# Filler bytes between SBUF tensors, and the router's selection spread over other ring steps, in a three-layer fp32 program

## The edit

Three filler tensors are added (56 and twice 8 floats per partition), two tensors of the attention are allocated later, and no instruction reads or writes the fillers. By sizes, modulo 512 bytes, `t_xn_hi` stays at 128; `f_w_hi`, `f_a_hi` and the attention's tensors ahead of its filler go from 384 to 96; `a_v` and `a_wv` go to 128; `m_yn_hi` goes from 352 to 96. `choose` is cut in two (`compare`, `choose`) and called at shared steps 1 and 2 for the first batch and 3 and 4 for the second, where both halves of a batch ran in one step (1, then 2). The turn moves from step 3 to step 5, the spreading from steps 4 to 7 to steps 6 and 7, with two banks in each. The low part of the second up tile moves from the end of the mixer's block to the beginning of the last block on GpSimd.

```diff
@@ mixer_block, gpsimd
-            pool.wait_ge(f.up_hi, 2)
-            low(pool, f, At(1), 1).then_inc(f.up_lo, 1)
@@ ffn_block
-    TURN_AT, SPREAD_AT = 3, 4
+    TURN_AT, SPREAD_AT = 5, 6
@@ gpsimd
+            lo(At(1), 1, up_hi, up_lo)
             pool.wait_ge(gw_copied, 2)
@@ scalar
-                if at.r is None and 0 <= at.phase - SPREAD_AT - 1 < 4:
+                if at.r is None and 0 <= at.phase - SPREAD_AT - 1 < 2:
                     keep_spread(at.phase - SPREAD_AT - 1)
...
             def keep_spread(n):
-                act.wait_ge(spread, n + 1)
-                act.activation(r.comb[:, 2 * n + 1:2 * n + 3, :],
-                               GBK[(SPREAD_AT + n) % 2][:, :].rearrange("p (a s) -> p a s", a=2), ACT.Copy).then_inc(spread_read, 1)
+                for v, bank in enumerate((GBK[(SPREAD_AT + n) % 2], UBK[(SPREAD_AT + n) % 2])):
+                    act.wait_ge(spread, 2 * n + v + 1)
+                    first = 4 * n + 2 * v + 1
+                    act.activation(r.comb[:, first:first + 2, :], bank[:, :].rearrange("p (a s) -> p a s", a=2),
+                                   ACT.Copy).then_inc(spread_read, 1)
@@ vector
-                if at.r is None and at.phase in (1, 2):
-                    choose(at.phase - 1)
+                if at.r is None and at.phase in (1, 3):
+                    compare(at.phase // 2)
+                if at.r is None and at.phase in (2, 4):
+                    choose(at.phase // 2 - 1)
...
-            def choose(b):
+            def compare(b):
...
                 c.link(dve.tensor_tensor(r.eq[:, :, :], r.eq[:, :, :], r.ltri[:, :, :], ALU.mult))
+
+            def choose(b):
+                pj = bc(r.prob[:, b, :].rearrange("p (a j) -> p a j", a=1), 1, EXPERTS)
+                pe_ = bc(r.prob[:, b, :].rearrange("p (e a) -> p e a", a=1), 2, EXPERTS)
                 c.link(dve.tensor_tensor(r.gt[:, :, :], pj, pe_, ALU.is_gt))
@@ tensor, gate(at)
-                if at.r is None and 0 <= at.phase - SPREAD_AT - 2 < 4:
-                    pe.wait_ge(spread_read, at.phase - SPREAD_AT - 1)
+                if at.r is None and 0 <= at.phase - SPREAD_AT - 2 < 2:
+                    pe.wait_ge(spread_read, 2 * (at.phase - SPREAD_AT - 2) + 1)
@@ up(at)
+                if at.r is None and 0 <= at.phase - SPREAD_AT - 2 < 2:
+                    pe.wait_ge(spread_read, 2 * (at.phase - SPREAD_AT - 2) + 2)
@@ spread_weights(n)
-                for v in range(2):
-                    out = GBK[(SPREAD_AT + n) % 2][:, v * TOK:(v + 1) * TOK]
-                    pe.matmul(out, r.sel[:, 2 * n + v, :], r.combT_hi[:, :], start=True, stop=False)
-                    mm = pe.matmul(out, r.sel[:, 2 * n + v, :], r.combT_lo[:, :], start=False, stop=True)
-                mm.then_inc(spread, 1)
+                pe.wait_ge(act_lo, SPREAD_AT + n + 1)
+                for v, bank in enumerate((GBK[(SPREAD_AT + n) % 2], UBK[(SPREAD_AT + n) % 2])):
+                    for h in range(2):
+                        out, which = bank[:, h * TOK:(h + 1) * TOK], r.sel[:, 4 * n + 2 * v + h, :]
+                        pe.matmul(out, which, r.combT_hi[:, :], start=True, stop=False)
+                        mm = pe.matmul(out, which, r.combT_lo[:, :], start=False, stop=True)
+                    mm.then_inc(spread, 1)
@@ program, SBUF tensors
         t.mix_rstd = sb("mix_rstd", [P, BATCH])
+        t.apart = sb("apart", [P, 56])
...
-            a.v_hi = sb("v_hi", [P, KD, 2 * HD], F32R)
-            a.v_lo = sb("v_lo", [P, KD, 2 * HD], F32R)
             a.q_all = sb("q_all", [P, BATCH, 2 * KVH, SEQ])
...
             a.wk_lo = sb("wk_lo", [P, KC, HD], F32R)
+            a.apart = sb("apart", [P, 8])
+            a.v_hi = sb("v_hi", [P, KD, 2 * HD], F32R)
+            a.v_lo = sb("v_lo", [P, KD, 2 * HD], F32R)
             a.wv_hi = sb("wv_hi", [P, KC, 2, HD], F32R)
...
             m.mt = sb("mt", [P, HALF])
+            m.apart = sb("apart", [P, 8])
             m.yn_hi = sb("yn_hi", [P, 2, TOK], F32R)
```

More of the change, by code:

```diff
@@ L1896, in body @@
                     turn_weights()
-                if at.r is None and 0 <= at.phase - SPREAD_AT < 4:
+                if at.r is None and 0 <= at.phase - SPREAD_AT < 2:
                     spread_weights(at.phase - SPREAD_AT)
```

## The computation

```python
x = x + xattn(layernorm(x), ctx, mask, Wq, Wk, Wv, Wo)      # 16 heads, 2048 context rows
x = x + ssm(layernorm(x), in_proj_w, conv_w, ..., out_proj_w)  # 64 heads, inner width 4096
x = x + ffn(layernorm(x), gate_w, w1, w2, shared_w1, shared_w2)

def ffn(x, gate_w, w1, w2, shared_w1, shared_w2):            # E = 16, I = 704, TOP_K = 6
    shared_out = silu_and_mul(xf @ shared_w1.T) @ shared_w2.T
    probs = softmax(xf @ gate_w.T)
    routing_weights, selected = top_k(probs, TOP_K)
    combine = zeros((T, E)).at[arange(T)[:, None], selected].add(routing_weights)
    gate_up = einsum('th,eoh->teo', xf, w1)
    act = silu_and_mul(gate_up)
    moe_out = einsum('te,tei,ehi->th', combine, act, w2)
    return moe_out + shared_out
```

## The kernel as it stood

| | |
|---|---|
| median of 3 executions | 2070.77 us |
| the profiled execution, own time | 2071.78 us |
| its span in the profile | 2070.1 us |
| TensorE busy | 1969.8 us (95%) |
| VectorE busy | 1252.6 us (61%) |
| ScalarE busy | 901.6 us (44%) |
| GpSimd busy | 868.7 us (42%) |
| mean granted TensorE clock | 0.979 of full |
| HBM read | 251.14 MB, 122 GB/s over the span |

### Its profile

The page is one execution under the profiler, slowest core; times in us unless marked ns, Lnnn a source line. Parts: engine busy times, 40 slices in busy tenths (PEclk is TensorE's granted clock), DMA queues, the critical chain, the costliest instruction groups (busy, mean ns, idle before and its releaser), DMA issues. The chain is left out here.

```text
span 2070.1 us, 35272 instructions
## 1 busy us (share of the span) xinstructions
PE 1969.8 (95%) x13422; PEld 1819.6 (88%) x13422; DVE 1252.6 (61%) x2235; ACT 901.6 (44%) x1369; POOL 868.7 (42%) x445
## 2 busy tenths in 40 slices
PE   7999999699999974999999988999999999999998
PEld 7989989588998964899999888999999999999998
DVE  5354443445344345787887786666666666666664
ACT  4343443334344343555555534444444444444442
POOL 0011111011112111556556544666666666666664
PEclk9999999899999996999999989999999999999999
DMA  7301111210111104454488278989899899899980
GB/s 218 98 31 41 37 44 44 81 53 31 42 36 38 40 21 121 128 148 142 138 193 196 68 152 165 181 180 197 179 185 199 179 190 187 175 188 190 182 179 21
DMA packets 335205, 254.56 MB, mean 123 GB/s; under 512 B 52244, under 2 KB 325718, under 8 KB 335032
## 3 DMA queue, kind: packets, MB, share of 16 engines
q1 hardware_dynamic: 335032, 252.25, 53.8%
HBM read 251.14 MB, written 1.05 MB: 122 GB/s over the span
## 5 line engine op out<-in xcount | busy, mean ns | idle before, releaser
L1578 POOL TENSOR_TENSOR f_w_lo<-f_wt,f_w_hi 128x1024 fp32r<-128x1024 f32 x198 | 536.7, 2711 | 335.0 <-ACT f_w_hi L1574 335.0
L70 PE MATMUL bank<-t_xn_hi,f_w_hi 128*128 128x256 f32 x2120 | 607.2, 286 | 14.3 <-DVE f_w_lo L1305 9.0
L71 PE MATMUL bank<-t_xn_lo,f_w_hi 128*128 128x256 f32 x2120 | 604.1, 285 | 0.0
L72 PE MATMUL bank<-t_xn_hi,f_w_lo 128*128 128x256 f32 x2120 | 603.8, 285 | 0.0
L70 PEld LDWEIGHTS bank<-t_xn_hi,f_w_hi 128*128 128x128 f32 x2120 | 410.7, 194 | 20.9 <-DVE f_w_lo L1305 9.3
L71 PEld LDWEIGHTS bank<-t_xn_lo,f_w_hi 128*128 128x128 f32 x2120 | 410.8, 194 | 5.1
L72 PEld LDWEIGHTS bank<-t_xn_hi,f_w_lo 128*128 128x128 f32 x2120 | 410.4, 194 | 0.0
L1574 ACT ACTIVATE f_w_hi<-f_wt 128x1024 fp32r<-128x1024 f32 x297 | 313.7, 1056 | 87.3 <-DVE f_wt L1564 87.2
L1564 DVE STREAM_TRANSPOSE f_wt<-f_nat 128x512 f32<-128x512 f32 x396 | 245.8, 678 | 0.0
L1760 DVE TENSOR_TENSOR f_sgc<-bank,r_comb 128x256 f32<-128x256 f32 x99 | 42.0, 425 | 278.3 <-ACT bank L1678 278.3
L1678 ACT ACTIVATE bank<-bank 128x256 f32<-128x256 f32 x99 | 36.4, 368 | 353.6 <-PE bank L72 353.6
(11 more groups left out here) (288 smaller groups left out, 4135.4 us busy)
## 6 DMA issues: line engine op xcount, KB each, us to landing
f_nat<-in_L_ffn_w SPq DMA_DIRECT2D x352, 256.0 KB, 5.1
m_nat<-in_L_attn_in_proj_w SPq DMA_DIRECT2D x256, 128.0 KB, 2.9
f_cols<-in_L_ffn_w SPq DMA_DIRECT2D x64, 512.0 KB, 10.0
a_w_nat<-in_L_xattn_Wo SPq DMA_DIRECT2D x32, 512.0 KB, 3.7
m_nat_c<-in_L_attn_out_proj_w SPq DMA_DIRECT2D x32, 512.0 KB, 4.1
f_cols<-in_L_ffn_w SPq DMA_DIRECT2D x32, 384.0 KB, 7.6
f_nat<-in_L_ffn_shared_w SPq DMA_DIRECT2D x44, 256.0 KB, 5.5
a_p<-in_L_xattn_Wq SPq DMA_DIRECT2D x16, 512.0 KB, 5.6
```

What stands on the lines that cost most here:

```text
L70: pe.matmul(out, sh, mh, start=first and i == 0, stop=False)
L71: pe.matmul(out, sh, ml, start=False, stop=False)
L72: mm = pe.matmul(out, sl, mh, start=False, stop=last and i == n - 1)
L1578: return eng.tensor_tensor(f.w_lo[:, at.par, w, :], f.wt[:, at.par, w, :], f.w_hi[:, at.par, w, :].bitcast(F32), ALU.subtract)
```

## On the chip

Run time went down by 1.3%.

The kernel after takes 2045.43 us (median of four executions, 2043.48 to 2046.59) where the kernel before took 2071.35 us beside it: a ratio of 0.9873, 95% interval 0.9856 to 0.9890, or 26 us less. The forecast was 2062 us with a range down to 2035 us: the time fell the forecast way, nearly three times as far as forecast.

The account below looks back on a forecast made before the run. The prediction took TensorE to bound the kernel, busy 1969.8 of 2070.1 us. Its terms summed as 2070.8 - 5.75 - 1.2 - 1.5 = 2062 us, with nothing for the fillers; range 2035 to 2069 us.

Parts of the forecast that it names:

- The step that failed: Fillers: nothing given for 256-column matmuls at 285 ns, as 512-column ones took 395 ns 32 bytes apart, 392 ns at none.
- the price of being wrong: Fillers: a gain of 5 ns in each 256-column matmul would be over 30 us; counted as nothing in the sum.
- The router's term: Router steps, 1245 to 1258 us: selection dealt over four steps saves 5.75 us TensorE idle and about 1.2 us lower clock.
- The end of the mixer's block: Low part taken out of the mixer's block (2.35 us from 1187.55): the block ends an estimated 1.5 us sooner.
- The slower way: DMA-filled tensors start 32, not 128, bytes past a boundary: last-layer transfers slow, TensorE waits, near 2085 us; chance of slower 0.11.

## Looking back

### Why the prediction was right in its direction and wrong in its size

The main cause of the measured 26 us is the fillers: alone they made the kernel 18.6 us faster (ratio 0.9910, 0.9894 to 0.9927), the router's new order and the moved low part, without the fillers, 6.2 us (0.9972). With the weights `f_w` 32 bytes below the tokens `t_xn` modulo 512, consecutive 256-column matmuls start 0.1168 us apart instead of 0.1198; the last layer's 99 steps of 48 such matmuls at 3.0 ns make 14 us. There the fillers alone took 16.8 us off (879.8 to 863.0 us), 2.1 us of it from waits in the router's steps that came out shorter in that profile. A second pair, in the attention, fell from 0.1200 to 0.1167 us over some 1500 distances, an estimated 5 us of TensorE's time; how much of it the kernel got was not measured alone.

- The step that failed: "so 32 bytes apart bought nothing there, and I give nothing for the 256-column matmuls". It rested on one pair of 512-column groups, 395 ns with the operands 32 bytes apart against 392 ns at the same place. That comparison was read rightly and carried too far. In those groups the weights move and the activations are stationary, over twice the columns, and this group answers the other way: the change took that distance away in the mixer, and the group fell from 395 to 389 ns. The large 256-column groups had never stood at a short distance in the kernel before (256 or 0 bytes, 285 and 283 ns), so its trace could not price them. The forecast noted this, named the price of being wrong (5 ns in each, over 30 us), and then put zero into the sum; the runs showed 3.0 ns.
- That the distance is what counts for these matmuls, and not something else in the fillers, is shown: with all tensors moved by 32 bytes and the distances kept the time stayed at 2045.8 us, and with distances of 64 and 128 bytes below and 32 above it was 2048.7, 2060.3 and 2053.5 us. That the two reads of one matmul stream, of weights and of tokens, hinder each other in SBUF is the likely reason, but only argued: no row shows such a stall.
- The Trainium skill, "SBUF — State Buffer", in the section "A bandwidth-pool intuition that's wrong (but worth ruling out)", gives TensorE a "2nd independent read port for LDWEIGHTS". If that made the two reads independent in time, their distance could not matter; the measurement decides, and 3 ns of 120 hang on it.
- The router's term held in the last layer. The forecast gave back 5.75 us of idle time and 1.2 us of lower clock, because the selection on VectorE would be dealt over four steps. In the profile after, the idle time of these steps is 1.6 us and the clock stays at 1.00 where it had fallen to 0.54 after the idle stretches; with the router's new order and the moved low part alone, without the fillers, the last layer is 7.8 us shorter. The 1.2 us was small: it stopped at 1258 us, and the kernel before still shows a clock of 0.61 from 1258 to 1262 us. VectorE does the same work and is still busy without a gap from 1250 to 1260 us, so that it fits the slack of each step isn't shown; the turn and the spreading of the weights were also moved two steps back, and no run separates the two.
- The end of the mixer's block held: for the low part taken out of it 1.5 us were forecast, and TensorE's wait there fell by 2.01 - 0.33 = 1.7 us. In the whole time these two terms, 8.45 us in the forecast, brought 6.2 us (3.5 to 8.1).
- The slower way, DMAs that suffer from the new starting places, came half true: the weights' 256 KB loads take 6.7 us to land instead of 5.1, and the queue's share rose from 53.8 to 59.3%. But TensorE didn't wait for them: with all tensors moved on by 32 bytes, which puts these destinations at 128 bytes modulo 512, the share is 54.7% and the time the same (2045.8 us).
- Not all matmuls that got cheaper shortened the kernel. In the mixer the price fell as much (0.1198 to 0.1168 us as means over its distances), 48 x 3 ns = 0.14 us in each of its steps, and a step became only 0.04 us shorter (342.7 to 341.5 us from the first to the last of its `m_mt` matmuls, over 31 steps). Of what was gained, 0.13 us reappears as a wait ahead of the turn of the output weights: between the last `t_xn` matmul and the turn lie 0.31 us in one step of the kernel after (1002.75 to 1003.06 us) and 0.18 us before (1004.49 to 1004.67 us). Over all its steps the distances between `t_xn` matmuls add up to 4.1 us less (170.6 to 166.5 us), and the way from them to the turn to 3.9 us more (9.4 to 13.3 us). There the mixer's step is set by something other than these matmuls; what, was not tried.

### What to carry to other kernels

Where TensorE is busy nearly all the time, the distance between matmul starts is the price to look at, and the offset of the stationary from the moving operand within 512 bytes is worth one trial: it costs filler bytes and no instruction, and here it was worth 0.9%. A null result from one shape (512 columns, roles swapped) says nothing of another; where the trace holds no example, give the term a range, not a zero. Work that makes one engine late for a step can be dealt over several steps; here its consumers were moved back with it.

### What the runs showed of the hardware

The distance's effect is graded and not the same on both sides. For 256 moving columns of `t_xn` over 128 stationary columns of `f_w` in the last layer the matmuls start 0.120 us apart at 256 bytes and at 128 below, 0.1183 at 32 above, 0.1179 at 64 below and 0.1168 at 32 below. In the mixer 64 below was even the best (0.1159 us as a mean, against 0.1168 at 32 below), so something beside this distance counts as well. The 512-column matmuls of `f_w` over `f_a` show it too: both lie at the same place modulo 512 in every kernel, yet their mean from start to start is 0.2289 us with both at 96 or 128 bytes and 0.2299, 0.2305 and 0.2309 us at 64, 0 and 160. Why is open. Within the attention, query weights that stayed at a multiple of 256 bytes from the tokens kept 0.1196 to 0.1198 us before and after, in the same kernel in which those at 32 below fell from 0.1197 to 0.1168.

The DMA queue's share for the same 252.25 MB depends on where the destinations start: 53.8% at 384 bytes modulo 512 (before), 54.7% at 128, 52.8% at 0, but 59.3% at 96, 58.7% at 64 and 60.2% at 160. The Trainium skill, "DMA: Bandwidth & Descriptors", section "How a descriptor splits into AXI transactions", says that a read must start at a multiple of 256 bytes, so that a descriptor which starts elsewhere fetches some bytes in vain. It speaks of reading, and here the places written to were moved; whether the rule holds for them no run shows. The shares would fit it for 0, 64, 96 and 160, but the starts at 128 past such a multiple (384 and 128 modulo 512) cost only 1 to 2 points.
